# Batch 1's norm and projections and batch 0's output, norm and routing put beside the groups of a banded attention

## What was changed

- The blocks `qkv_of_batch` and `first_batch` are gone. Their work becomes two generators, `second` (batch 1's norm and projections, beside the groups from 0 on; drained at group 4) and `first` (batch 0's output, norm and routing, beside the groups from 4 on; drained behind group 7). Each engine takes two slots of them a step.
- The output is made by single tiles (`out_by_tiles_*`) with two PSUM banks in place of three. The banks come from the attention: the transposed scores have two banks in place of three, and the maxima are turned in a bank of the weighed values.
- The maxima of a group go out in two DMAs in place of six and are turned one step later. The loads of groups 0 and 1 are issued at the end of the experts before.
- In the experts the norm has 14 slots in place of 7 and the routing 30 in place of 20; the slots hold less each. Batch 1's routing weights are stored at `p == PAIRS` in place of `PAIRS - 4`.

```diff
 def attend_banded(nc, env, tag):
-    FREE_ST, FREE_SC = 3, 2
+    FREE_ST, FREE_SC = 2, 2
-    TURN = 0
+    TURN = 1
-        st = [ps(f"st{i}", [P, W2], F32) for i in range(3)]
+        st = [ps(f"st{i}", [P, W2], F32) for i in range(2)]
-        turn = ps("turn", [P, 2 * CH], BF16)
+        bank = [ps(f"side{i}", [P, CH], F32) for i in range(2)]
+        turn = pv[0][:, :].bitcast(BF16)
...
-                for i in range(3):
-                    for half in range(2):
-                        row, m = HALF * half + MAXROW + i, HG * TB * i + PAIR * TB * half
-                        sp.dma_start(qs[k][row:row + 1, :, :].rearrange("p j t -> p (j t)"),
-                                     mt[m:m + PAIR * TB, :]).then_inc(max_ready, 16)
+                for half in range(2):
+                    row, m = HALF * half + MAXROW, 3 * PAIR * TB * half
+                    sp.dma_start(qs[k][row:row + 3, :, :].rearrange("p j t -> p (j t)"),
+                                 mt[m:m + 3 * PAIR * TB, :]).then_inc(max_ready, 16)
...
+            stages(stage)
+            store_weights(sp, env, q1, 0)
+            sp.wait_ge(env.comb_stored[0], 32)
...
         def _(pe):
+            def second_batch():
+                yield from norm_of_batch_tensor(pe, env, n2, bank)
+                yield from qkv_tensor(pe, env, n2, v2, bank)
+
+            def first_batch():
+                pe.wait_ge(v2.v_out, 2)
+                yield from out_by_tiles_tensor(pe, env, o, bank, 0)
+                yield from norm_of_batch_tensor(pe, env, n1, bank)
+                yield from route_tensor(pe, env, n1, q1, bank)
...
+                beside = second if n < G else first
+                if n == G:
+                    rest_of(second)
+                    pe.wait_ge(u_out, ONE + 2 * G)
                 for s in range(STEPS):
...
+                    next(beside, None)
                     for off, kk, qt in score_blocks(s, k, nxt, nxt2):
                         scores(n + off, kk, qt)
                     if s:
                         weigh(n, k, s - 1)
                     if s == STEPS - AHEAD + TURN and nxt:
                         turn_max(n + 1)
+                    next(beside, None)
                 weigh(n, k, STEPS - 1)
             stages(stage)
+            rest_of(first)
...
         def _(dve):
+            def reduce_tile(n, k, qt, beside=None):
                 first = 0 if qt else WIN
                 for pr in range(2):
...
+                    if beside and pr == 0:
+                        next(beside, None)
...
-                        reduce_tile(n + off, kk, qt)
+                        reduce_tile(n + off, kk, qt, beside)
+                    if not blocks:
+                        next(beside, None)
+                    next(beside, None)

+OUT_SLOTS, NORM_SLOTS, ROUTE_SLOTS = 3 * ROUNDS_OUT + 1, 14, 30
-OUT_SLOTS, NORM_SLOTS, ROUTE_SLOTS = 3 * ROUNDS_OUT + 1, 7, 20

+def out_by_tiles_tensor(pe, env, o, bank, b):
+    def turn(t):
+        if t:
+            pe.wait_ge(o.att_ready, t)
+        for g in range(G):
+            mm = pe.transpose(bank[0][:, g * P:(g + 1) * P], env.u[:, G * b + g, t * P:(t + 1) * P], env.ident[:, :])
+        mm.then_inc(o.ut_done, 1)
+
+    def turn_back(t):
+        pe.wait_ge(o.att_ready, t + 1)
+        if t:
+            pe.wait_ge(o.x_ready, t)
+        pe.transpose(bank[1][:, 0:P], o.att[:, t % 2, :], env.ident[:, :]).then_inc(o.at_done, 1)
+
+    def project(t):
+        pe.wait_ge(o.attT_ready, t + 1)
+        pe.matmul(bank[1][:, P:2 * P], o.attT[:, t % 2, :], env.wo[:, :], start=True, stop=True).then_inc(o.out_done, 1)
+
+    turn(0)
+    yield
+    yield
+    for t in range(TB):
+        turn_back(t)
+        yield
+        project(t)
+        if t < TB - 1:
+            turn(t + 1)
+        yield

 def experts(nc, env, tag, last):
...
+                if p == PAIRS:
+                    store_weights(sp, env, q1, 1)
...
-                if p == PAIRS - 4:
-                    store_weights(sp, env, q1, 1)
...
                 sp.wait_ge(env.stored[0], STORES)
+                for n in range(2):
+                    load_group(sp, env, n, n)

-        banded_attention(nc, env, "B")
             moe_buffers(nc, layer, env, "M2")
-            first_batch(nc, env, "M2f")
+            use_output(env, env.b)
+            banded_attention(nc, env, "B", len(env.semaphores))
             experts(nc, env, "M2ex", True)
```

More of the change, by code:

```diff
@@ L255, in first_batch @@
                 yield from out_tensor(pe, env, o, bank, 0)
-                yield from norm_of_batch_tensor(pe, env, n1, bank)
-                yield from route_tensor(pe, env, n1, q1, bank)
+                yield from norm_of_batch_tensor(pe, env, n1, bank, SHORT_NORM)
+                yield from route_tensor(pe, env, n1, q1, bank, SHORT_ROUTE)
             def second_batch():
@@ L334, in first_batch @@
             def first_batch():
-                for _ in range(OUT_SLOTS + NORM_SLOTS):
+                for _ in range(OUT_SLOTS + SHORT_NORM):
                     yield
-                yield from route_scalar(act, env, n1, q1, bank, 0, copies=False)
+                yield from route_scalar(act, env, n1, q1, bank, 0, copies=False, slots=SHORT_ROUTE)
             beside = first_batch()
@@ L485, in stage @@
                     max_rows(n + 1, (k + 1) % 3)
+                if n + 3 == G:
+                    store_stacks(sp, env, v2, 1)
+                if n == G:
+                    for p in range(WT_RING):
+                        load_matrices(sp, env, p)
             stages(stage)
+            store_weights(sp, env, q1, 0)
+            sp.wait_ge(env.comb_stored[0], 32)
         @block.gpsimd
@@ L498, in stage @@
                 n = r * 3 + k
+                if n + 1 == G:
+                    pool.wait_ge(v2.v_out, 2)
                 if nxt:
@@ L536, in turn_max @@
                 pe.wait_ge(m_step, 4 * n + 4)
-                pe.transpose(turn[0:3 * HG * TB, 0:P], mparts[:, :, :].rearrange("p a m -> p (a m)"),
+                if n:
+                    pe.wait_ge(u_out, ONE + 2 * n - 1)
+                pe.transpose(turn[0:3 * HG * TB, 0:P], mparts[:, :, :, :].rearrange("p h a m -> p (h a m)"),
                              env.ident16[:, :]).then_inc(turned, 1)
+            def second_batch():
[6 more added lines that the diff above has]
+                yield from route_tensor(pe, env, n1, q1, bank)
+            second, first = second_batch(), first_batch()
             pe.sem_inc(st_done, ONE)
@@ L586, in copy_max, with second_batch, first_batch @@
                 act.wait_ge(turned, n + 1)
-                if not (isinstance(n, int) and n == 0):
-                    act.wait_ge(max_ready, n * MAX_IN)
+                if n:
+                    act.wait_ge(max_ready, n * ROWS_IN)
                 act.copy(mt[:, :], turn[0:3 * HG * TB, 0:P]).then_inc(m_copied, 1)
+            def second_batch():
+                yield from norm_of_batch_scalar(act, env, n2, bank)
+                yield from qkv_scalar(act, env, v2, bank, 1)
+            def first_batch():
+                yield from out_by_tiles_scalar(act, env, o, bank, 0)
+                yield from norm_of_batch_scalar(act, env, n1, bank)
+                yield from route_scalar(act, env, n1, q1, bank, 0)
+            second, first = second_batch(), first_batch()
             copy_max(0)
@@ L615, in _, with second_batch, first_batch @@
             dve.sem_inc(red_done, FREE_SC)
-            def reduce_tile(n, k, qt):
+            def second_batch():
+                yield from norm_of_batch_vector(dve, env, n2, 1)
+                yield from qkv_vector(dve, env, v2, bank, 1)
+            def first_batch():
+                yield from out_by_tiles_vector(dve, env, o, bank, 0)
+                dve.wait_ge(o.x_ready, TB)
+                yield from norm_of_batch_vector(dve, env, n1, 0)
+                yield from route_vector(dve, env, q1)
+            second, first = second_batch(), first_batch()
+            def reduce_tile(n, k, qt, beside=None):
                 first = 0 if qt else WIN
@@ L650, in stage @@
                 n = r * 3 + k
+                beside = second if n < G else first
+                if n == G:
+                    rest_of(second)
                 for s in range(STEPS):
-                    for off, kk, qt in score_blocks(s, k, nxt, nxt2):
-                        reduce_tile(n + off, kk, qt)
+                    blocks = score_blocks(s, k, nxt, nxt2)
+                    for off, kk, qt in blocks:
+                        reduce_tile(n + off, kk, qt, beside)
                         if qt == STEPS - 1:
                             cut_max(n + off, kk)
+                    if not blocks:
+                        next(beside, None)
+                    next(beside, None)
             stages(stage)
+            rest_of(first)
 WARMING = 110
@@ L755, in _ @@
             norm = norm_of_batch_vector(dve, env, second, 1)
-            for _ in range(3):
```

(110 more changed lines are left out.)

129 lines of the change are left out of this document (44 added, 85 removed).

## What the kernel has to compute

```python
x = x + attn_a(layernorm(x))
x = x + ffn(layernorm(x))
x = x + attn_b(layernorm(x))      # valid = (j <= i) & (j >= i - 32 + 1)
x = x + ffn(layernorm(x))

def ffn(x):
    shared = silu(x @ sg_w.T) * (x @ su_w.T) @ sd_w.T
    scores = sigmoid(x @ gate_w.T) + gate_bias          # 8 groups of 8 experts
    ...                                                 # best 4 groups, of these the best 6 experts, weights normed
    h = silu(einsum('th,eih->eti', x, eg_w)) * einsum('th,eih->eti', x, eu_w)
    routed = einsum('eti,ehi,te->th', h, ed_w, comb)
    return shared + routed
```

## Where the time went without the edit

| | |
|---|---|
| time, median of 3 | 1254.93 us (1249.84 to 1260.67) |
| profiled execution: time, span | 1258.97 us, 1257.1 us |
| TensorE busy | 1082.9 us (86%), 6278 matmuls |
| VectorE busy | 960.0 us (76%), 2188 instructions |
| ScalarE busy | 686.8 us (55%) |
| GpSimd busy | 423.0 us (34%) |
| granted TensorE clock, mean | 0.897 |

### One profiled run, no edit

One profiled execution on the slowest core, in us unless ns is written; L12 is line 12 of the kernel. 1 busy time (PEld: TensorE's weight loads), 2 busy tenths in 40 slices (PEclk: granted clock), 3 DMA queues, 4 the chain that ended last, 5 costly groups with the idle time before them and its releaser, 6 DMA issues. The chain is left out here.

```text
span 1257.1 us, 18664 instructions
## 1 busy us (share of the span) xinstructions
PE 1082.9 (86%) x6278; PEld 435.3 (35%) x6278; DVE 960.0 (76%) x2188; ACT 686.8 (55%) x1047; POOL 423.0 (34%) x352
## 2 busy tenths in 40 slices
PE   6586999999999988989989993688854988999998
PEld 4111222222222334434444441233342543444443
DVE  8599999999998567787767765777335768777775
ACT  2103787778777854656655651345512555666665
POOL 3004055322000124555545550000001555555654
PEclk8555999999999989999999996689755999999999
DMA  8220022202200144557747833121012646667662
GB/s 316 53 50 26 20 53 73 73 21 52 50 1 7 34 124 130 156 144 193 184 116 200 210 78 100 47 59 54 3 38 65 166 120 157 186 189 197 187 188 64
DMA packets 72903, 131.62 MB, mean 105 GB/s; under 512 B 13400, under 2 KB 48344, under 8 KB 72808
## 3 DMA queue, kind: packets, MB, share of 16 engines
q1 hardware_dynamic: 70320, 122.50, 36.6%
q10 hardware_dynamic: 2488, 7.93, 1.8%
HBM read 115.08 MB, written 14.91 MB: 103 GB/s over the span
## 5 line engine op out<-in xcount | busy, mean ns | idle before, releaser
L374 DVE TENSOR_REDUCE Aatt_mx<-Aatt_sc 128x1 f32<-128x512 f32 x512 | 317.7, 684 | 25.7 <-PE Aatt_sc L222 25.2
L325 ACT ACTIVATE Aatt_prob<-Aatt_st 128x1024 f32<-128x1024 f32 x256 | 247.7, 1022 | 77.4 <-PE Aatt_st L231 76.7
L222 PE MATMUL Aatt_sc<-ks,qs 48*128 48x512 bf16 x512 | 171.8, 430 | 42.8 <-DVE Aatt_mx L374 20.5
L1755 POOL TENSOR_TENSOR M1ex_low<-M1ex_hid,M1ex_high 128x512 f16<-128x512 f32 x132 | 153.6, 1164 | 149.8 <-ACT M1ex_high L1654 72.3
L1755 POOL TENSOR_TENSOR M2ex_low<-M2ex_hid,M2ex_high 128x512 f16<-128x512 f32 x132 | 153.6, 1164 | 136.5 <-PE M2ex_acc L1610 81.9
L1648 ACT ACTIVATE M2ex_sil<-M2ex_ring,unscale 128x512 f32<-128x512 f32 x132 | 90.7, 687 | 96.9 <-PE M2ex_ring L1593 96.8
L1648 ACT ACTIVATE M1ex_sil<-M1ex_ring,unscale 128x512 f32<-128x512 f32 x132 | 90.7, 687 | 95.7 <-PE M1ex_ring L1593 95.4
L242 PE MATMUL Aatt_pv<-Aatt_prob,vg 128*32 128x512 f32 x1024 | 141.0, 623 | 0.6 <-ACT Aatt_prob L325 0.6
L1692 DVE SCALAR_TENSOR_TENSOR M2ex_ring<-M2ex_ring,unscale,M2ex_sil 128x512 f32<-128x512 f32 x132 | 100.1, 758 | 48.8 <-ACT M2ex_sil L1648 44.6
L1692 DVE SCALAR_TENSOR_TENSOR M1ex_ring<-M1ex_ring,unscale,M1ex_sil 128x512 f32<-128x512 f32 x132 | 100.0, 757 | 48.5 <-ACT M1ex_sil L1648 44.0
L222 PEld LDWEIGHTS Aatt_sc<-ks,qs 48*128 48x128 bf16 x512 | 37.4, 95 | 240.0 <-DVE Aatt_mx L374 217.7
(11 more groups left out here) (423 smaller groups left out, 1863.4 us busy)
## 6 DMA issues: line engine op xcount, KB each, us to landing
M1ex_cb<-comb SPq DMA_DIRECT2D x130, 256.0 KB, 4.0
M2ex_cb<-comb SPq DMA_DIRECT2D x130, 256.0 KB, 3.9
M_wt<-wsplit SPq DMA_DIRECT2D x132, 192.0 KB, 3.9
wsplit<-split_cut SPq DMA_DIRECT2D x9, 704.0 KB, 4.5
qs<-stack SPq DMA_DIRECT2D x32, 96.0 KB
ks<-stack SPq DMA_DIRECT2D x30, 96.0 KB
split_raw<-in_wg_dram ACTq DMA_DIRECT2D x3, 704.0 KB, 7.0
split_raw<-in_wu_dram ACTq DMA_DIRECT2D x3, 704.0 KB, 13.3
```

The lines of the kernel that those rows point to most:

```text
L222: pe.matmul(sc_bank(k, i)[:, :], qs[k][rows, jp, qt * P:(qt + 1) * P], ks[k][rows, jp, h * CH:(h + 1) * CH], start=True, stop=True).then_i ...
L325: act.activation(prob[e % 4][:, :, :].rearrange("p a c -> p (a c)"), st[pr][:, :, :].rearrange("p a c -> p (a c)"), ACT.Exp, scale=SCALE). ...
L374: dve.tensor_reduce(mx[k][:, m, part // 2:part // 2 + 1], sc_bank(k, i)[:, :], AX.X, ALU.max).then_inc(red_done, 1)
L1755: pool.tensor_tensor(low[q % 3][:, :], hid[q % 3][:, :], high[q % 3][:, :], ALU.subtract).then_inc(low_ready, 1)
```

## Measured

New time over old: 0.950, so faster.

| | before | after |
|---|---|---|
| time, median (4 runs each) | 1257.8 us | 1195.7 us (1190.26 to 1196.98) |
| ratio, with its 95% interval | 1 | 0.950 [0.9456, 0.9543] |
| profiled execution: time, span | 1258.97 us, 1257.1 us | 1196.98 us, 1195.2 us |
| TensorE busy | 1082.9 us (86%) | 1070.7 us (90%) |
| VectorE busy | 960.0 us (76%) | 957.0 us (80%) |

The account below looks back on a forecast made before the run. Two serial stages around the attention, with almost nothing overlapping, were taken to set the end. Terms: -21.5 - 46 - 8 + 32 = -43 us, so 1212 us, range 1194 to 1232 us.

Parts of the forecast that it names:

- The stages that go: Serial stages around the banded attention: 21.5 us of the first go, 46 us of the second, with about 5 us staying bare.
- What the attention pays back: Attention groups lengthen by 32 us from the moved work: 8 us in groups 0 and 1, 24 us in groups 4 to 7.
- For batch 1's work: Groups 0 and 1 get 11.7 us more of VectorE work each and become an estimated 8 us longer through short waits.
- For batch 0's work: Groups 4 to 7 get 23.5 us of VectorE and some 12 us of TensorE: 24 us longer, most in group 4.
- The experts: In the experts' first parts TensorE idles 10.3 and 8.5 us; finer slots should return about 8 us in all.
- The feared case: Beside the attention, some 83 slots each stall the in-order engines about 1 us: 83 us back, about 1270 us; slower 0.03.

## Review

### Why the prediction was right in direction and range, and where it missed

The forecast was 43 us less, 1212 us (1194 to 1232; its terms add up to 43.5); measured were 62 us less, 1195.7 us, at the lower edge of the range. The main cause of the outcome: batch 0's output, norm and routing were a serial stage of 51.8 us with VectorE busy 23.5 us and TensorE 21.8 us at a clock of 0.52; beside the last four groups the same work makes the attention some 14.4 us longer, so 36 us of the 62 come from there. The finer slots in the experts give 25 us more (20.8 us measured by themselves, 1233.7 beside 1254.5 us). Batch 1's half gives only about 5, and stages that the change hardly touches took 4 us more. No run moves batch 0's half by itself; the nearest pair agrees with this account: with batch 1's work done ahead of the scores in the attention's block, and batch 0's beside the last four groups, the kernel took 1189.6 us, and with the finer slots alone 1233.7, so 44 us come from batch 0's half and the rebuilt attention block together.

- **The stages that go.** Of the first serial stage all but some 1 us was forecast to go, 21.5 us, of the second all but 5 us, 46; the trace shows 22.3 and some 50. The second was sized too small because the store of the routing weights was taken to stay bare behind the routing: the routing now ends at 904.7 us, 9 us ahead of the block's end, and the store goes beside the last group.
- **What the attention pays back.** Forecast 32 us for the moved work, measured 31.7, but the parts are not those forecast. For batch 1's work 8 us were forecast in groups 0 and 1, and 10.8 came; then another 6.4 in group 2, which the forecast had not at all: the late store of batch 1's stacks left TensorE waiting 7.1 us for group 4's keys. With the store moved ahead of the maxima, group 2 took 13.2 in place of 21.9 us and the kernel 1185.8 us. For batch 0's work 24 us were forecast, and 14.4 came (9.8, 4.1, 0.7 and -0.2 us in groups 4 to 7): most of it in group 4, as forecast; the routing cost next to nothing, as argued, and the hops of the output between four engines waited little, 3.7 us in all where TensorE waits for the divided heads. And these are net sizes: the forecast put nothing for the groups themselves, but TensorE's waits for the rows of the maxima fell from 7.2 to 0.8 us, and with nothing beside them groups 0 to 3 took 53.6 us in place of 57.8. The right total is luck: errors that cancel.
- **The experts.** This term failed: finer slots in the experts were to return 8 us, measured were 24.6. It counted the idle time of TensorE in two stretches only, 18.8 us, and took 8 of it. TensorE was idle for 17.6 us in the whole of the first expert stage and 16.3 us in the second, the start and end included; now it is 7.9 and 8.5. Of the 24.6 us, 17.5 are such idle time. The other 7.1 us are busy time, for which the forecast had no term: the same 1324 and 1292 matmuls took 284.3 and 275.1 us before and 279.3 and 273.0 us after. That goes with the clock: before, the granted clock was 0.83, 0.91 and 0.91 in the 20 us around the three norms, and in the changed kernel it is 1.00 in such windows. No run changes the clock alone.
- **The range.** That the time lies in the range is luck in part: with the late store put right it is 1185.8 us, below the 1194 us of the range.

How both hang together is seen in the kernel before, beside the first norm of the first experts. GpSimd, VectorE and TensorE, from the timelines of the three engines:

```profile
497.27 1.64 POOL L1110 TENSOR_TENSOR M1exln_r<-M1exln_ve,minus_half 128x8 f32<-128x8 f32 x1
498.94 0.17 DVE L1085 TENSOR_TENSOR M1exln_r<-M1exln_r 128x8 f32<-128x8 f32 x1 [3.57 <-POOL M1exln_r L1110]
496.38 0.38 PE L1597 MATMUL M1ex_ring<-M_xl,M_wt 128*128 128x512 f16 x1
496.60 0.38 PE L1598 MATMUL M1ex_ring<-M_xh,M_wt 128*128 128x512 f16 x1
499.95 0.73 PE L1133 MATMUL M1ex_side<-ident,M1exln_xn 128*128 128x128 f32 x2 [2.97 <-DVE M1exln_xn L1092]
501.93 0.73 PE L1133 MATMUL M1ex_side<-ident,M1exln_xn 128*128 128x128 f32 x2 [1.24 <-DVE M1exln_xn L1092]
...
502.45 0.63 PE L1607 MATMUL M1ex_acc<-M1ex_high,M_wt 128*128 128x512 f16 x1
502.87 0.64 PE L1608 MATMUL M1ex_acc<-M1ex_high,M_wt 128*128 128x512 f16 x1
...
506.57 0.38 PE L1607 MATMUL M1ex_acc<-M1ex_high,M_wt 128*128 128x512 f16 x1
506.79 0.38 PE L1608 MATMUL M1ex_acc<-M1ex_high,M_wt 128*128 128x512 f16 x1
```

A side task needs one small root from GpSimd. VectorE, in order, waits 3.57 us for it and does none of the experts' work meanwhile; TensorE, in order, waits 2.97 and then 1.24 us for the tiles that VectorE has yet to norm. Ahead of the waits the matmuls of 512 columns start 0.22 us apart; behind them 0.42 us apart, at half the clock; and from 506.6 us on 0.22 us apart again. The Trainium skill, in "TensorE: Matmul & The Clock Gate", section "Wait — 56ns, not 53.3ns?", gives 426.7 and 215.7 ns from start to start for matmuls of that width at 1.2 and 2.4 GHz; this trace agrees with both, with 0.42 and 0.22 us.

- **What of it each slot took away.** With the norm alone in finer slots the kernel took 1245.7 us beside 1256.5 before, with the routing alone 1247.8: 10.8 and 8.7 us, and the two profiles show the norm freeing TensorE of the wait for normed tiles, the routing of the wait for VectorE's products. An empty slot ahead of the use of the root, with TensorE's turn one slot later, brought 3 us or nothing (ratio 0.997 [0.994, 1.000]); it left 10.0 of the 13.1 us that TensorE waits for normed tiles.
- **The feared case.** Feared was 1 us of stall for each of 83 slots beside the attention, for a time of 1270 us. It did not come: the attention grew by 31.7 us, that is 0.38 us a slot, the 7.1 us for the keys included.
- **Batch 1's half.** With its work done ahead of the scores, in the same block, the kernel took 1189.6 us, no more than the changed kernel's 1195.7: what was gained by putting it beside the groups, the longer groups and the late store took back. With the store early in both, work beside the groups is ahead again, 1185.8 beside 1189.6 us, so the overlap by itself is worth some 4 us here. Some of the gain needs no overlap of the work at all: with one block less and the loads of groups 0 and 1 issued earlier, the way from the first experts to the first exponential took 40.3 us in place of 44.5, although all of batch 1's work lay in it; which of the two did it is not shown.

### What to carry to other kernels

Work that is moved beside a stage pays by how long it stood bare, less what it lengthens the stage. Here batch 0's half stood bare for 51.8 us and went partly beside groups in which VectorE had rested: it gave 36 us. Batch 1's half stood bare for about 22 us and went beside busy groups: it gave about 5. So the two are to be summed apart. When a producer moves, follow its data to the end: a store that stands in program order behind another wait can make a later stage wait, as group 2 did for 7.1 us. In a stage that one engine binds, count that engine's idle time over the whole stage, every norm and routing in it, and allow for a slower clock behind its waits (here up to some 2 us for a norm, and nothing in other places). And cut all side tasks finely: with the norm alone cut finely, the wait for VectorE's products, which the routing's slots shorten, grew from 5.5 to 10.0 us.

### What the runs showed of the hardware that was not expected

TensorE stood at its full clock in nearly all of the experts' windows, and the mean over the stage went only from 0.97 to 0.99 in the first and from 0.98 to 0.99 in the second; yet 7.1 of the 24.6 us that the experts gained are busy time of the same matmuls. In the kernel before, waits of 2.97 and 1.24 us shortly one after the other were followed by some 4 us of matmuls at half the clock, in which 2 us were lost; so those 4.2 us of waits cost about 6.2.

But the clock does not fall behind every such wait. Windows of 20 us, first two of the kernel before, then two of the kernel with one empty slot ahead of the use of the root:

```profile
493.10:513.10 20.00, 15.64 (x69) 7.53 (x68) 11.82 (x33) 9.32 (x16) 9.20 (x8) 0.83 0.40 108
533.10:553.10 20.00, 14.75 (x65) 5.89 (x66) 18.80 (x39) 9.75 (x15) 10.46 (x9) 1.00 0.52 132
...
493.20:513.20 20.00, 16.55 (x86) 8.64 (x86) 14.42 (x34) 11.35 (x19) 10.80 (x10) 1.00 0.52 139
997.40:1017.40 20.00, 16.56 (x69) 7.93 (x68) 13.14 (x32) 9.90 (x17) 8.72 (x8) 0.83 0.41 110
```

The second window has more idle time than the first, in shorter waits (2.07 us the longest), and stays at the full clock. The last two hold the same pair of waits of TensorE for normed tiles, 1.89 and then 1.42 us: behind the first pair the 512-column matmuls start 0.22 us apart, behind the second 0.43 us. So the price of such a wait in clock is a range, from nothing to some 2 us here, and one profile does not settle it.
